# The first sequence's latents, two queries and four units of scores moved into the second feed-forward chunk

**Trace summary.** How to read it: one execution, slowest core, us unless ns; L and a number is a source line. 1 busy time by engine, 2 the same in 40 slices (tenths; PEclk the granted TensorE clock), 3 DMA queues, 4 the chain that set the end, 5 groups by cost and what they waited for, 6 DMA issues and landing times.

```text
span 919.6 us, 13351 instructions
## 1 busy us (share of the span) xinstructions
PE 883.6 (96%) x4791; PEld 713.6 (78%) x4791; DVE 554.5 (60%) x1512; ACT 465.9 (51%) x1184; POOL 238.7 (26%) x292
## 2 busy tenths in 40 slices
PE   9999999998579899999999999999998899999997
PEld 8788888887566778778787787877876688888886
DVE  7777452228777777777777777777776722232222
ACT  4333210015688888878788887888876210010000
POOL 3003040003453454433544335343440030000000
PEclk9999999999889999999999999999999999999999
DMA  9964400004001110111101111010200790000001
GB/s 308 370 272 197 165 1 1 1 1 158 21 1 47 46 47 1 47 47 47 46 2 46 47 46 47 2 46 27 95 1 1 294 392 1 1 18 29 1 1 46
DMA packets 17313, 68.15 MB, mean 74 GB/s; under 512 B 2080, under 2 KB 3632, under 8 KB 14432
## 3 DMA queue, kind: packets, MB, share of 16 engines
q1 hardware_dynamic: 17120, 66.94, 19.6%
q10 hardware_dynamic: 128, 0.37, 0.1%
HBM read 47.90 MB, written 19.40 MB: 73 GB/s over the span
## 4 chain that ended last, share of the span: by engine, by line
PE 86%; ACT 6%; DVE 4%; issue 2%; POOL 1%; DMA 1%; SPq 0%; POOLq 0%; DVEq 0%; ACTq 0%
PE bank L556 26%; PE bank L579 13%; PE bank L748 12%; PE bank L798 10%; PE bank L781 7%; PE bank L766 7%; ACT PR L1013 2%; PE bank L711 2%; ACT SB L1000 2%; PE bank L726 1%; PE bank L727 1%; PE bank L729 1%; PE bank L728 1%; PE bank L730 1%; PE bank L700 1%
## 5 line engine op out<-in xcount | busy, mean ns | idle before, releaser
L556 PE MATMUL bank<-XT,W 128*128 128x512 f32 x1056 | 248.7, 390 | 2.1 <-DVE XT L1100 1.6
L556 PEld LDWEIGHTS bank<-XT,W 128*128 128x128 f32 x1056 | 197.3, 188 | 43.3 <-DVE XT L1100 2.0
L1013 ACT ACTIVATE PR<-PR,low 128x512 f32<-128x512 f32 (+3 forms) x256 | 142.3, 556 | 55.0 <-DVE low L1335 54.6
L875 ACT ACTIVATE S<-bank 128x512 f32<-128x512 f32 x44 | 26.3, 598 | 249.8 <-PE bank L556 249.8
L1138 DVE TENSOR_TENSOR H<-bank,S 128x512 f32<-128x512 f32 x44 | 30.4, 690 | 195.0 <-PE bank L556 195.0
L748 PE MATMUL bank<-KT,QH 128*128 128x512 f32 (+3 forms) x512 | 133.9, 343 | 2.0 <-DVE low L1335 2.0
L468 POOL TENSOR_TENSOR QF<-QF,SB 64x512 f32<-64x512 f32 x64 | 81.8, 1278 | 206.3 <-DVE SB L1324 203.7
L1335 DVE CUSTOM_DVE_ANT_0 PR<-bank,mask 128x512 f32<-128x512 f32 (+3 forms) x256 | 115.2, 485 | 8.2 <-PE bank L748 5.2
L766 PE MATMUL bank<-ident,PR 128*128 128x128 f32 x640 | 102.1, 274 | 9.0 <-DVE PR L1346 6.9
L579 PE MATMUL bank<-W,HH 128*128 128x512 f32 x352 | 109.4, 392 | 1.2 <-issue 1.2
L798 PE MATMUL bank<-WVO,OT 128*128 128x512 f32 x384 | 102.0, 403 | 1.3 <-DVE QF L1322 1.3
(11 more groups left out here) (117 smaller groups left out, 1143.8 us busy)
## 6 DMA issues: line engine op xcount, KB each, us to landing
w_scratch<-W SPq DMA_DIRECT2D x11, 1536.0 KB, 6.0
W<-w_scratch SPq DMA_DIRECT2D x11, 1536.0 KB, 18.9
PV<-in_pair_v SPq DMA_DIRECT2D x16, 576.0 KB, 4.0
WF<-in_ffn_w SPq DMA_DIRECT2D x10, 768.0 KB, 12.0
PQ<-in_pair_q SPq DMA_DIRECT2D x16, 448.0 KB, 4.7
out<-xres SPq DMA_DIRECT2D x2, 1024.0 KB, 4.2
xres<-in_x SPq DMA_DIRECT2D x4, 256.0 KB, 5.3
xres<-in_x SPq DMA_DIRECT2D x1, 1024.0 KB, 15.2
```

The costliest lines, as they stand in the source:

```text
L556: mm = pe.matmul(b[:], W[slot(j)][:, 2 * i + w, k * P:(k + 1) * P], XT[:, x, k, :], start=((k, w, x) == order[0]), stop=((k, w, x) == orde ...
L1013: nc.scalar.activation(PR[:, u % 4, i:i + N], PR[:, u % 4, i:i + N], ACT.Exp, bias=low[:, u % 4, q:q + 1], scale=-1.0, accum_out=sums[:, u ...
```

**Timings so far.**

| what | value |
|---|---|
| median of 3 runs | 921.77 us (920.29 to 922.2) |
| the profiled execution's own time | 921.34 us |
| its span | 919.6 us |
| PE (TensorE matmul) busy | 883.6 us, 96% of the span |
| DVE (VectorE) busy | 554.5 us, 60% |
| ACT (ScalarE) busy | 465.9 us, 51% |
| POOL (GpSimd) busy | 238.7 us, 26% |
| PE busy in 230 to 345 us (slices 11 to 15 of 40), tenths | 5, 7, 9, 8, 9 |

**Computes.**

```python
# x: 2 sequences of 512 tokens, width 512
x = x + 0.5 * ffn(layernorm(x))     # ffn: 512 -> 1376 -> 512, silu(gate) * up, LoRA rank 16 on all three
x = x + attn(layernorm(x))
x = x + 0.5 * ffn(layernorm(x))     # the same weights again

def attn(h):                        # 32 heads, causal, per sequence
    q = (rmsnorm(h @ Wq_a) @ Wq_b)              # 192 latents -> 32 x (128 + 64)
    ckv = h @ Wkv_a                             # 64 compressed + 64 for the rotary key
    kv = rmsnorm(ckv[:64]) @ Wkv_b              # -> 32 x (128 key + 128 value)
    scores = rope(q) . rope(k) * 192 ** -0.5, masked to the lower triangle
    return softmax(scores) @ v @ Wo
```

**Modification.** The latents of tiles 0 to 3 (the first sequence), the absorbed weights of two pairs of heads, the queries of both for the first sequence, and the scores of the first four units (less the last two parts of the fourth) are put between the matmuls of the second feed-forward chunk. So the first four query blocks are (pair 0, sequence 0), (pair 1, sequence 0), (pair 0, sequence 1), (pair 1, sequence 1). Behind the chunk come the transposed probabilities and values of those four units, laid between the latents of tiles 4 to 7, and the steps begin at unit 4. The work itself is the same.

Banks: the feed-forward holds banks 0, 1 and 4 to 7, so that what is put into it shares banks 2 and 3. For tiles 4 to 7 there is one bank for the transposed inputs, one for the projection, one for the turned latents, where there were two of each; `LQ`, which takes the scaled latents, has one buffer instead of two. The tiles of the attention are laid out anew over the weight tiles, in the order in which the second chunk is done with them, and the last feed-forward reloads its weights into tiles in another order (`SLOT2`), each as soon as what lies over it is used.

```diff
...
 def fills(u):
 
     work = []
-    if u % 4 == 2 and u // 4 + 2 < N_PAIRS:
+    if u % 4 == 2 and 6 <= u and u // 4 + 2 < N_PAIRS:
         work.append(("turn", u // 4 + 2))
-    if u % 4 == 0 and u // 4 + 1 < N_PAIRS:
+    if u % 4 == 0 and 8 <= u and u // 4 + 1 < N_PAIRS:
         work.append(("absorb", u // 4 + 1))
     if u % 4 == 0:
         work.append(("wvo", u // 4 - 1))
-    if u % 2 == 0 and 4 <= u:
+    if u % 2 == 0 and 8 <= u:
         work.append(("values", (u - 4) // 2))
     if u % 2 == 1 and (u + 3) // 2 < N_PB:
         work.append(("queries", (u + 3) // 2))
...
-FIRST = 2
-STEPS = range(FIRST, FIRST + UNITS)
+EARLY = 4
+STEPS = range(EARLY, UNITS + 2)
 OUT_AT = 10
 RING_USES = {"turn": (), "absorb": ("ab",), "wvo": ("wvo",), "queries": ("q0", "q1"), "values": ()}
+RING_EARLY = 6
...
+
+        def lat_x_bank(t):
+            return bank[2 if t < CT else 5]
+
+        def lat_bank(t):
+            return bank[3 if t < CT else 6]
+
+        def lat_turn_bank(t):
+            return bank[2 if t < CT else 7]
+
+        def lat_x(t):
+            return XT2a if t < CT else XT2b[:, t % 2]
...
+                ln_rstd(1, 0)
+                pool.wait_ge(s_delta, 3 * HT)
+                normalized(1, 0, XN2a[:])
+                for t in range(1, CT):
+                    pool.wait_ge(s_xt[1], t)
+                    normalized(1, t, XN2a[:])
+                    rms(t - 1)
+                rms(CT - 1)
+                rotary_weights(0)
+                rotary_weights(1)
+                rotate(0)
+                rotate(1)
+
+                ln_rstd(1, 1)
+                for t in (CT + 2, CT + 3):
+                    nc.gpsimd.tensor_scalar(XN2b[:, t - CT, :], xres[:, t, :], mv[:, t, 0:1], rstd[:, t:t + 1],
+                                            ALU.subtract, ALU.mult).then_inc(s_xnp, 1)
+                for t in range(CT, TT):
+                    rms(t)
+                rotate(2)
+                rotate(3)
+                rotary_weights(2)
                 for u in STEPS:
...
             def turn_latent_x(t):
 
-                pe.wait_ge(s_xn[1], t + 1)
-                if t >= 2:
-                    pe.wait_ge(s_xlo[1], t - 1)
+                if t < CT:
+                    pe.wait_ge(s_xn[1], t + 1)
+                elif t < CT + 2:
+                    pe.wait_ge(s_xn[1], t + 1)
+                else:
+                    pe.wait_ge(s_xnp, t - CT - 1)
+                if 2 <= t < CT:
+                    pe.wait_ge(s_llo, 4 * (t - 1))
+                if t == CT:
+
+                    pe.wait_ge(s_otlo, 1)
+                if t > CT:
+                    pe.wait_ge(s_xlo[1], t)
                 for k in range(KD):
-                    src = (XN2a, XN2b)[t // CT]
-                    mm = pe.matmul(bank[t % 2][:, k * P:(k + 1) * P], src[:, t % CT, k * P:(k + 1) * P], ident[:],
+                    src = XN2a[:, k * P:(k + 1) * P] if t < CT else XN2b[:, t - CT, k * P:(k + 1) * P]
+                    mm = pe.matmul(lat_x_bank(t)[:, k * P:(k + 1) * P], src, ident[:],
                                    start=(k == 0), stop=True, is_transpose=True, skip_group_check=True)
                 mm.then_inc(s_xt[1], 1)
+
+            def project(t):
+                pe.wait_ge(s_xlo[1], t + 1)
+                if t == 0:
+                    pe.wait_ge(s_walo, 1)
+                if t == CT:
+
+                    pe.wait_ge(s_y[0], CT * (NC + 1))
+                elif t >= 1:
+                    pe.wait_ge(s_lq, 3 * t)
+                    pe.wait_ge(s_ckk, t)
+                for k in range(KD):
+                    for x, w in ((0, 0), (0, 1), (1, 0)):
+                        mm = pe.matmul(lat_bank(t)[:, 0:LAT], lat_x(t)[:, x, k, :], WA[:, w, k, :],
+                                       start=(k == 0 and x == 0 and w == 0), stop=(k == KD - 1 and x == 1))
+                mm.then_inc(s_lat, 1)
+
+            def turn_latents(t):
+                pe.wait_ge(s_lq, 3 * (t + 1))
+                pe.wait_ge(s_ckk, t + 1)
+                if t > CT or t == CT - 1:
+
+                    pe.wait_ge(s_llo, 4 * t)
+                for k in range(4):
+                    mm = pe.matmul(lat_turn_bank(t)[:, k * P:(k + 1) * P], LQ[:, k, :], ident[:],
+                                   start=(k == 0), stop=True, is_transpose=True, skip_group_check=True)
+                mm.then_inc(s_lturn, 1)
...
+            def second_chunk():
+
+                pe.wait_ge(s_xlo[0], NC * CT)
+                for j in range(HT):
+                    gate_or_up(0, 1, j, 0)
+                    if 1 <= j <= CT:
+                        turn_latent_x(j - 1)
+                    if j == 5:
+                        turn_latents(3)
+                        absorb(0)
+                    if j == 8:
+                        scores(0, 1)
+                    if j == 9:
+                        scores(1, 1)
+                    if j == 10:
+                        scores(2, 1)
+                    gate_or_up(0, 1, j, 1)
+                    if 1 <= j <= CT:
+                        project(j - 1)
+                    if j == 5:
+                        absorb(1)
+                    if j == 8:
+                        scores(0, 2)
+                    if j == 9:
+                        scores(1, 2)
+                    if j == 10:
+                        scores(2, 2)
+                    if j >= 1:
+                        down(0, 1, j - 1)
+                    if 2 <= j <= CT:
+                        turn_latents(j - 2)
+                    if j == 5:
+                        queries(0)
+                    if j == 6:
+                        queries(1)
+                    if 7 <= j:
+                        scores(j - 7, 0)
+                down(0, 1, HT - 1)
...
-                        queries(0)
-
-                latents(first_weights)
-
-                pe.wait_ge(s_llo, 4 * TT)
-                queries(1)
-                for u in range(FIRST):
+                scores(3, 1)
+                scores(3, 2)
+                for u in range(2):
                     for n in range(3):
-                        scores(u, n)
+                        turn_probs(u, n)
+                values(0)
+                turn_latent_x(4)
+                for n in range(3):
+                    turn_probs(2, n)
+                project(4)
+                turn_latent_x(5)
+                for n in range(3):
+                    turn_probs(3, n)
+                turn_latents(4)
+                project(5)
+                turn_latent_x(6)
+                turn_latents(5)
+                project(6)
+                turn_latent_x(7)
+                turn_latents(6)
+                project(7)
+                values(1)
+                turn_latents(7)
                 queries(2)
+                absorb(2)
+                queries(3)
                 for u in STEPS:
...
+            def attention():
+                work_of = {"absorb": absorbed, "wvo": value_weights, "queries": rotary, "values": values_lo}
+
+                row_max(3, 1)
+                row_max(3, 2)
+                dve.wait_ge(s_rstd[1], 2)
+                for t in (CT, CT + 1):
+                    nc.vector.tensor_scalar(XN2b[:, t - CT, :], xres[:, t, :], mv[:, t, 0:1], rstd[:, t:t + 1],
+                                            ALU.subtract, ALU.mult).then_inc(s_xn[1], 1)
+                normalize(2)
+                values_lo(0)
+                latent_inputs_lo(4)
+                normalize(3)
+                keys(4)
+                latent_inputs_lo(5)
+                split_turned(4)
+                keys(5)
+                latent_inputs_lo(6)
+                split_turned(5)
+                keys(6)
+                latent_inputs_lo(7)
+                split_turned(6)
+                keys(7)
+                values_lo(1)
+                split_turned(7)
                 rotary(2)
+                absorbed(2)
+                rotary(3)
                 for u in STEPS:
...
```

More of the change, by code:

```diff
@@ L81, in ring_uses @@
 def ring_uses():
[L83 removed]
+    before = [("absorb", 0), ("absorb", 1), ("queries", 0), ("queries", 1), ("queries", 2), ("absorb", 2), ("queries", 3)]
     uses = [(n, i) for work, i in before for n in RING_USES[work]]
@@ L644, in chunk @@
                     turn_next(n, c, 3)
[L645 to L649, removed]
                 down(n, c, HT - 1)
[L652 to L686, removed]
-                    first_weights(t)
@@ new lines, in absorb @@
+            def absorb(p):
+                pe.wait_ge(s_pq[p % 2], 16 * (p // 2 + 1))
+                if p == 1:
+                    pe.wait_ge(s_llo, 4 * QT4)
+                q_bank_free(pe, "ab", p)
+                wq = PQ[:, p % 2, 0:PE_AT].rearrange("p (h i r) -> p h i r", h=2, i=2)
+                wk = PQ[:, p % 2, K_AT:].rearrange("p (h c) -> p h c", h=2)
+                b = q_bank("ab", p)
+                for h in range(2):
+                    for i in range(2):
```

(232 more changed lines are left out.)

635 lines of the change are left out of this document (254 added, 381 removed).

**Effect.** New time over old: 1.0175, so slower.

The changed kernel took 937.85 us (median of 4 runs, 936.13 to 937.9) against 921.32 us for the kernel before (median of 4 runs): a ratio of 1.0175, 95% interval 1.0158 to 1.0193. It is 16.5 us slower. The profiled execution has a span of 936.1 us, against 919.6.

The account below looks back on a forecast made before the run. TensorE was taken to bound the kernel nearly everywhere. The first score of unit 4 near 287 us against 277.5, less 7 us coming back, left plus 3 us; it predicted 925 us, between 913 and 935.

Parts of the forecast that it names:

- work done ahead of time comes back as time: By the first score of unit 4, two units of turned probabilities and both blocks of values are done: 7 us back.
- the serial tiles: Behind the chunk, each projection waits for the previous tile's keys: 6.6 us a tile, 21 us for three more tiles.
- the lower clock: Behind the chunk, PE is less than half busy and may be granted a lower clock; no time was given.
- the stretch behind them: Turned latents, queries and rotary for unit 4 take about 11 us; its first score starts near 287 us.
- The work in the chunk: In the second chunk, moved work costs its own matmuls, about 26 us, perhaps 2 us of stalls; end near 236 us.
- The end of the first four units and the first tile behind the chunk: Behind the chunk, the tail of units 0 to 3 and tile 4 take 19 us.
- Its pauses, which were to stay about as before: The ramp from unit 4 was to pause about as before.
- "Most" of the pauses of the kernel before: Between 205 and 345 us, about 22 us of PE pauses, most of them around 240 to 255 us.

**Why the prediction was wrong.**

The direction was right: slower, because the tiles behind the chunk become serial. The size was not: 925 us with a range up to 935, and 937.85 measured. The step that failed is the one by which work done ahead of time comes back as time: 7 us were booked for it, and nothing came back. Two terms were too small as well, that of the serial tiles, in which the lower clock stood at no time at all, and that of the stretch behind them.

The main cause of the measured outcome is that the second sequence's four latent tiles, left behind the chunk with one projection bank and one buffer for the scaled latents, run one after another. Giving them two of each, and issuing each projection ahead of the turned latents of the tile before it as the kernel before does, took the kernel from 937.85 to 926.13 us: 11.7 of the 16.5 us. The second buffers alone left it at 937.98 us and the order alone at 937.39. The lower clock is part of this cause: from 115 us to the first output product TensorE was busy for 192.0 us where the same matmuls took 183.5 us before, and it paused for 30.2 us instead of 22.2, so that about half of the loss is slower work, at a granted clock of 0.82 and 0.88 in the two stretches behind the chunk where it was 0.87 and 1.00, and half is pauses.

Point by point:

- The work in the chunk costs only its own matmuls. Right: PE (TensorE matmul) was busy 23.0 of 23.0 us in the window read there, paused once for 1.05 us in the whole chunk, and the chunk ended at 235.4 us where 236 was forecast.
- The end of the first four units and the first tile behind the chunk take 19 us. They took 17.6. This error of 1.4 us went the other way and hid a part of the two that follow.
- The latent tiles behind it become serial. Right in mechanism, and mis-sized: 21 us for the last three tiles was forecast (three of its own 6.6 us are 19.8), 25.9 measured. The chain from squares to keys was as forecast (4.2 us), but the projections in it took 2.9 to 3.55 us instead of 2.0. With TensorE kept busy by matmuls of no use, at a granted clock of 1.00 instead of 0.74, the three took 21.4 us, close to the 21. So the missing term is the clock, 4.5 us. The prediction named it and put no time on it.
- About 11 us from there to the first score of unit 4. It took 14.55 us, and 12.56 with the clock at 1.00: 2.0 us are the clock again, and 1.6 us were counted too short. In all the first score came at 293.4 us instead of 287.
- "7 us come back", since by the first score of unit 4 two units of turned probabilities and both blocks of values are already done. This step failed. At the first score of unit 4 the changed kernel was 15.9 us behind, at the first output product 16.5 us: nothing had come back. Between the two, the kernel before, then the changed kernel, then the one with the rotary weights of pair 2 ahead of the rotation of block 3 (us, busy time and count by engine, granted clock, DMA share, GB/s):

```profile
277.49:320.72 43.23, 38.99 (x249) 29.57 (x247) 31.68 (x97) 35.84 (x96) 17.08 (x19) 1.00 0.15 49
```

```profile
293.39:337.20 43.81, 35.89 (x187) 28.17 (x187) 27.93 (x88) 32.38 (x86) 19.91 (x27) 0.88 0.15 48
```

```profile
294.69:336.13 41.44, 33.31 (x187) 26.01 (x188) 27.72 (x88) 32.45 (x86) 20.37 (x27) 0.96 0.15 51
```

  PE had some 60 matmuls less to do, and the stretch did not get shorter. Its pauses, which were to stay about as before, grew from 4.2 to 7.9 us. A lower clock is not the whole reason: with the weights moved PE needed 33.3 us at 0.96 instead of 39.0, and the stretch took 41.4 us, so that 1.8 us of 5.7 came back. GpSimd's order, which the prediction did not look at, is one link. At the same clock of 0.92 the stretch took 43.3 us with the change's order (the kernel with the extra matmuls) and 41.5 us with the weights moved (and two banks). That the chains of rotary, row maxima and exponentials set the rest is argued from the pauses, not shown.
- "Most" of the pauses of the kernel before lie around 240 to 255 us. That was a misreading: PE paused for 7.8 us there, of 22.2 between 205 and 345 us.
- These errors make up the miss: 6.4 us at the first score of unit 4, and the 7 us that did not come back, give 925 + 13.4 = 938.4 us, within 0.6 us of the measured time.

With both repairs, the two banks and buffers with their order and the rotary weights of pair 2 ahead of the rotation of block 3, the kernel took 924.16 us against 921.32. No run took this rest apart, but the traces show where it lies. At the first score of unit 4 the repaired kernel is 4.2 us behind the kernel before (281.65 against 277.49), and from there to the first output product it gains 1.8 us (41.5 us against 43.2). Of the 4.2 us, 0.6 are there before the first feed-forward matmul (15.74 against 15.17 us, which differs from trace to trace in this way) and 1.05 are the one pause in the chunk. From the end of the chunk to that score PE pauses for 15.0 us instead of 18.0, and from there to the first output product for 7.6 us instead of 4.2: 22.6 us against 22.2. So even with both repairs the hiding removed no pauses on balance; it moved them. What makes those that are left is open. The single bank for the transposed inputs of tiles 4 to 7 may have a part: in the repaired kernel two projections wait 0.71 and 0.34 us for those inputs, and no run gave that bank back.

**What to carry to other kernels.**

Work moved into a stretch where the engine never pauses removes pauses only if what it leaves behind is no more serial than it was. Count the banks and buffers of the half that stays, and look at the order of its instructions: here one of each, with the projection behind the turned latents, cost 11.7 us, and with both given back the hiding still gained nothing. A second buffer needs the order on TensorE as well, since neither helped without the other. Put a time on the lower clock when new pauses are expected: here it cost 6.5 us up to the first score of unit 4. And do not book work done ahead as a gain in a stretch that is not bounded by that engine.

**What was not expected of the hardware.**

Extra matmuls made the kernel 6.8 us faster. They filled pauses of 2.5 to 3.9 us, and the granted clock over the three tiles went from 0.74 to 1.00.

The clock did not fall in the same way after the same pause. In the changed kernel and in the one with the second buffers but the change's own order, PE does the same up to the turned latents of tile 4 and pauses 2.54 us before them. Behind that pause the projection took 3.40 us in the first and 2.03 us in the second, one trace each:

```profile
252.95 0.63 PE L719 MATMUL bank<-ident,LQ 128*128 128x128 f32 x4 [2.54 <-DVE LQ L1439]
253.46 3.40 PE L708 MATMUL bank<-WA,XT2b 128*128 128x320 f32 x12
```

```profile
252.73 0.63 PE L726 MATMUL bank<-ident,LQ 128*128 128x128 f32 x4 [2.54 <-DVE LQ L1446]
253.24 2.03 PE L715 MATMUL bank<-WA,XT2b 128*128 128x320 f32 x12
```

The second kernel's whole time was still 937.98 us. In the kernel with only the rotary weights moved, which does the same up to there as well, the pause was again 2.54 us and the projection took 3.55 us. So a part of what the clock costs here differs between traces whose instructions up to there are the same.
